# Sixteen-block rows of a five-pass graph kernel: the first four rows of the last pass interleaved with the pass before it

## The chip, the cores and the metric

One core of a Trainium2 chip runs one program. The metric is the device time of one execution in microseconds (us). Three runs of the kernel before gave a median of 3148.3 us (3147.44 to 3149.32).

## The reference, cut to what matters

x is 8192 x 64, adj is 8192 x 8192, both float32. Four layers follow each other, each on h = max(layernorm(x), 0) and each added to x:

```python
h = relu(ln(x)); x = x + adj @ (h * keep / 0.9)
h = relu(ln(x)); x = x + relu(concat([h, adj @ h / max(deg, 1)]) @ W.T)
h = relu(ln(x)); x = x + 1 - 0.1 * h - 0.01 * sum(h * (adj @ h), axis=1)
h = relu(ln(x))
w = adj * adj
for W, b in ((W0, b0), (W1, b1), (W2, b2)):
    h = (w @ h) @ W.T + b
x = x + h
```

So adj is multiplied three times as it stands and three times squared, and each product needs the whole result of the one before. adj has 268 MB and doesn't fit in SBUF, so it is read from HBM again and again.

## The kernel before, in words

**Blocks and passes.** adj is cut into 16 x 16 blocks of 512 x 512 (1 MB, held as 128 partitions x 4 tiles x 512). A visit (`Visit`, line 62) loads one block (r, j) and multiplies it with the vectors h of column block j into the sum of row r. Five passes s = 1 to 5 make 256 + 136 + 136 + 136 + 136 = 800 visits. Rows of the passes go up or down in turn (`ORDER`, line 34). A visit that is `paired` serves the product that is being made and the next one in one load: while a row of the fourth pass is made, the columns whose row of the fourth is complete can already be multiplied for the fifth. What is left for a pass is then only the other triangle. The fourth pass makes the second squared product, from row 15 down to row 0, row r from columns r to 15. The fifth makes the third, row r from columns r down to 0, also from row 15 down, and adds what the fourth kept for it.

**Vectors.** h3, h4, h5 (`needs`, line 195) are the inputs of the three squared products. Column j of h4 is there when row j of the third pass is done, column j of h5 when row j of the fourth is done, each after a chain of steps.

**One visit on the engines.** Work is ordered by phases; a visit of the fourth or fifth pass has one. SyncE loads the block into one of NA = 5 buffers `adj`, once the visit five places back has let its buffer go (lines 485 to 495). ScalarE squares all 128x2048 in place (L774 in the fourth, L766 in the fifth).
- A fourth-pass block is split: `hi` is a rounded copy of 3 of its 4 tiles, made by ScalarE (L781) in every other squared phase and by VectorE (L895) in the others (line 246), `lo` is the rest, made by VectorE (L902). `split_block` (line 599) then runs a matmul of the fourth tile as float32 ("direct"), six with `hi` and three with `lo`. There are NH = 2 buffers of `hi` and `lo`. The block buffer is free after the direct matmul and after `lo`.
- A fifth-pass block is `whole`: `half_block` (line 574) multiplies its four tiles as float32 with 64 columns of weights each, in the two halves of the array by turns. The block buffer is free when its last matmul is done (line 490). VectorE has nothing to do with it. In the trace all these matmuls carry line 568, and a float32 one shows as two records.

**PSUM.** Six banks hold the open sums of rows (`_banks`, line 297), two more the turned results. One row of the fourth takes one bank ("pair": own sum in the lower half, the sum for the fifth in the upper), one row of the fifth takes one ("lone").

**Order of the fourth.** `middle_visits` (line 111) is a planner with estimates of block costs: it takes at each step the visit that can start first, the lowest row first, opens a row if a bank is free and keeps one for the first unfinished row. It starts with `free` banks, and two more after 7 us (line 125). `final_visits` (line 163) lists the fifth row by row. Where both are followed out, the fourth starts with the diagonal blocks of six rows: (14,14), (13,13), (12,12), (15,15), (11,11), (10,10), then (14,15), and so on. Phases are numbered from 0; the fourth has phases 784 to 919, the fifth 920 to 1055.

**Steps at the end of a row** (`_steps`, line 257). A row of the fourth ends with: take (VectorE L945 adds the lower half to the part kept earlier, into `lhs`; ScalarE L803 keeps the upper half), turn (TensorE, L704), split (VectorE L998, L863, L865, L866 write h5). A row of the third has the longer chain take, turn (L687 and the products of "outer"), split, keep (ScalarE L820), outer, dots. A row of the fifth: take (ScalarE L806), turn (16 short matmuls), add (VectorE L968). `PACES` (line 49) gives the distances in phases at which the steps are queued, the widest that still puts them ahead of the phase that first needs the result; with no room they are all queued in the row's last phase. Each engine executes its instructions in the order of the phases: first that of the block, then those of the steps.

Of the kernel before, what the change touches and what calls it, by code (L numbers as in the profile page):

```python
# [17 lines left out]
ACC_BANKS = 6  # L18
# [15 lines left out]
ORDER = {1: ASCENDING, 2: DESCENDING, 3: ASCENDING, 4: DESCENDING, 5: DESCENDING}  # L34
# [20 lines left out]
RELEASE_US = 7.0  # L55
LATENCY = {1: 10.0, 2: 16.0, 3: 7.0, 4: 6.0}
PAIRED_US = {2: 5.2, 3: 5.2, 4: 2.95}
DIAGONAL_US = {2: 3.4, 3: 5.7, 4: 3.4}
BANKS_OF_ROW = {2: (1, 1), 3: (2, 0), 4: (1, 0)}


class Visit:


    def __init__(self, s, r, j, paired, whole=False):
        self.s, self.r, self.j, self.paired, self.whole = s, r, j, paired, whole
        self.plain = s in (1, 2, 3)
        self.square = s >= 3 or s == 2 and paired
        self.phases = []
# [25 lines left out]
def first_visits():  # L95
    window = 3
    out = []
    for j in range(NB):
        out += [Visit(1, r, j, False, r == 0) for r in range(window) if r <= j]
    for r in range(1, NB):  # L100
        ahead = [Visit(1, r + window - 1, j, False) for j in range(r + window - 1, NB)]
        paired = [Visit(1, r, j, True, r > LAST_SPLIT_ROW) for j in range(r)]
        first = min(len(ahead), 4)
        out += ahead[:first]
        spread = [((k + 0.5) / max(len(ahead) - first, 1), v) for k, v in enumerate(ahead[first:])]
        spread += [((k + 1.0) / len(paired), v) for k, v in enumerate(paired)]
        out += [v for _, v in sorted(spread, key=lambda item: item[0])]
    return out


def middle_visits(s):

    order = ORDER[s]
    out = []
    own_ready = {i: 0.0 for i in range(NB)}
    own_ready[0] = LATENCY[s - 1]  # L120
    next_ready = {}
    left = {i: [i] + list(range(i)) for i in range(NB)}
    held = {i: 0 for i in range(NB)}
    whole = sum(BANKS_OF_ROW[s])
    free, releases = ACC_BANKS - 2, [(RELEASE_US, 2)]
    t = 0.0
    while any(left.values()):
        first = min(i for i in left if left[i])
        closed = [i for i in range(NB) if not held[i]]
        candidates = [(i, c) for i in range(NB) if held[i] for c in left[i] if c == i or c in next_ready]  # L130
        candidates += [(i, c) for i in closed[:2] for c in left[i] if c == i or c in next_ready]
        best = None
        for i, c in candidates:
            at = max(t, own_ready[c], next_ready[c] if c != i else 0.0)
            opens = BANKS_OF_ROW[s][0] * (not held[i]) if c == i else whole - held[i] if i else 0
            if c == i == 0:
                opens = whole
            kept = 0 if i == first else whole - held[first]
            have = free + sum(n for when, n in releases if when <= at)
            for when, n in sorted(releases):  # L140
                if opens and have < opens + kept and when > at:
                    at, have = when, have + n
            if opens and have < opens + kept:
                continue
            key = (at, i, c == i, c)
            if best is None or key < best:
                best = key
                taken = opens
        at, i, diagonal, c = best
        paired = not diagonal  # L150
        free += sum(n for when, n in releases if when <= at) - taken
        releases = [(when, n) for when, n in releases if when > at]
        held[i] += taken
        left[i].remove(c)
        t = at + (PAIRED_US if paired else DIAGONAL_US)[s]
        out.append(Visit(s, order[i], order[c], paired))
        if not left[i]:
            next_ready[i] = t + LATENCY[s]
            releases.append((t + RELEASE_US, held[i]))
    return out  # L160


def final_visits():
    out = []
    for r in ORDER[5]:
        out += [Visit(5, r, j, False, True) for j in range(r, -1, -1)]
    return out


class Plan:  # L170
    def __init__(self):
        self.visits = first_visits() + middle_visits(2) + middle_visits(3) + middle_visits(4) + final_visits()
        self.rows = {}
        left = {}
        for q, v in enumerate(self.visits):
            v.q = q
            left[v.s, v.r] = left.get((v.s, v.r), 0) + 1
        for v in self.visits:
            left[v.s, v.r] -= 1
            v.ends_row = left[v.s, v.r] == 0  # L180
        for s in ORDER:
            ends = [v.r for v in self.visits if v.s == s and v.ends_row]
            for i, r in enumerate(ends):
                self.rows[s, r] = Row(s, r, i)
        self.order = {s: [r for i, r in sorted((w.i, w.r) for w in self.rows.values() if w.s == s)] for s in ORDER}
        self._phases()
        self._steps()
        self._splits()
        self._banks()
        self._turned()  # L190
# [868 lines left out]
```

## Time and profile before

| | |
|---|---|
| runs | 3148.3 us median, 3147.44 to 3149.32 |
| profiled execution | 3146.16 us |
| its span, first to last instruction | 3144.3 us |
| TensorE busy (matmul) | 3042.2 us, 97% |
| VectorE busy | 2251.6 us, 72% |
| ScalarE busy | 1999.9 us, 64% |
| HBM read | 851.74 MB, 274 GB/s over the span |
| mean granted TensorE clock | 0.998 of full |

The span is cut into 40 slices of 78.6 us on the page. The fourth pass begins at 2352 us (slice 30) and its last block ends at 2785.5 us (slice 36); the fifth fills the rest. "DMA" is the busy share of the 16 DMA engines. "PEld" is the load of weights on TensorE, and idle time of an engine stands with the one that released it.

### The profile page before, as it was taken

The numbers are of one execution on the slowest core, as the hardware profiler recorded it, in microseconds if no ns is written. First come the engines' busy times: TensorE is split into PE (matmuls) and PEld (weight loads), VectorE is DVE, ScalarE is ACT, GpSimd is POOL, SyncE is SP. The second block draws the span as 40 slices with busy tenths as digits, with TensorE's granted clock in tenths as the row PEclk, the third lists the DMA queues.
The fourth block names the chain that finished last, engine by engine and source line by source line (L and its number), as shares of the span: only waits on it lengthen the run. The fifth ranks groups of instructions, "written<-read, shape, count | busy, mean of one in ns | idle before, by whom it ended". The sixth has DMA issues, their size and how long they took to land. (4 is left out here: it accounts for less than half of the span.)

```text
span 3144.3 us, 31517 instructions
## 1 busy us (share of the span) xinstructions
PE 3042.2 (97%) x11297; PEld 1898.1 (60%) x11297; DVE 2251.6 (72%) x2958; ACT 1999.9 (64%) x1420; POOL 137.0 (4%) x183
## 2 busy tenths in 40 slices
PE   8999999999999999999999999999999999988887
PEld 4666655544456666666666676676666666742223
DVE  8767788888789888888877778878887787730000
ACT  2344433210168888777778776767667888877776
POOL 1000000000000000000011110000000000000000
PEclk9999999999999999999999999999999999999999
DMA  9899988888845555555545555555567889999997
GB/s 358 347 350 343 340 328 325 316 298 306 299 175 194 203 207 204 208 205 205 203 173 189 192 192 203 192 190 199 196 216 286 331 339 346 343 378 421 421 420 325
DMA packets 124074, 862.20 MB, mean 274 GB/s; under 512 B 15437, under 2 KB 15886, under 8 KB 21518
## 3 DMA queue, kind: packets, MB, share of 16 engines
q1 hardware_dynamic: 115200, 838.91, 71.2%
q0 software_dynamic: 6912, 18.88, 1.7%
q10 hardware_dynamic: 1806, 2.39, 0.2%
q8 instruction: 89, 1.46, 0.2%
q14 instruction: 67, 0.55, 0.0%
HBM read 851.74 MB, written 8.39 MB: 274 GB/s over the span
## 5 line engine op out<-in xcount | busy, mean ns | idle before, releaser
L902 DVE TENSOR_TENSOR lo<-adj,hi 128x1536 fp32r<-128x1536 f32 (+1 forms) x850 | 1425.0, 1681 | 415.7 <-ACT hi L781 396.2
L568 PE MATMUL ps<-hi,h 128*128 128x512 f32 (+1 forms) x4068 | 1403.3, 473 | 2.9 <-ACT hi L781 2.9
L781 ACT ACTIVATE hi<-adj 128x1536 fp32r<-128x1536 f32 (+1 forms) x667 | 933.4, 1401 | 711.9 <-PE ps L568 593.4
L568 PE MATMUL ps<-adj,h_whole 128*128 128x512 f32 (+1 forms) x2112 | 1084.1, 596 | 2.1 <-DVE h L866 1.3
L568 PEld LDWEIGHTS ps<-hi,h 128*128 128x128 f32 (+1 forms) x4068 | 766.2, 190 | 526.9 <-issue 392.5
L774 ACT ACTIVATE adj<-adj 128x2048 f32<-128x2048 f32 x392 | 739.2, 1901 | 1.7 <-PE ps L568 1.2
L568 PE MATMUL ps<-lo,h 128*128 128x512 f32 (+1 forms) x2418 | 704.7, 396 | 6.9 <-DVE lo L902 5.0
L568 PE MATMUL ps<-adj,h_raw 128*64 128x512 f32 (+1 forms) x1500 | 575.3, 602 | 74.2 <-ACT adj L766 59.6
L568 PEld LDWEIGHTS ps<-lo,h 128*128 128x128 f32 (+1 forms) x2418 | 451.7, 188 | 129.5 <-DVE lo L902 26.1
L568 PEld LDWEIGHTS ps<-adj,h_whole 128*128 128x128 f32 (+1 forms) x2112 | 376.0, 184 | 152.7 <-issue 95.5
L568 PEld LDWEIGHTS ps<-adj,h_raw 128*64 128x64 f32 (+1 forms) x1500 | 195.8, 161 | 380.6 <-issue 246.8
L766 ACT ACTIVATE adj<-adj 128x2048 f32<-128x2048 f32 x136 | 259.3, 1909 | 79.2 <-DMA adj<-adj_in 78.3
L968 DVE TENSOR_TENSOR xb<-ps,xb 128x256 f32<-128x256 f32 x16 | 6.8, 425 | 340.2 <-PE ps L568 340.2
L895 DVE TENSOR_SCALAR hi<-adj 128x1536 fp32r<-128x1536 f32 x183 | 180.3, 985 | 34.6 <-ACT adj L774 26.3
L917 DVE TENSOR_TENSOR total<-total,adj 128x1024 f32<-128x1024 f32 x105 | 128.1, 1220 | 5.3
L918 DVE TENSOR_TENSOR total<-total,adj 128x1024 f32<-128x1024 f32 x105 | 128.6, 1225 | 3.6
L759 ACT ACTIVATE std<-var 128x4 f32<-128x4 f32 x64 | 12.7, 198 | 147.7 <-DVE var L849 147.7
L531 POOL DMA_DIRECT2D x_s<-xb x48 | 26.5, 553 | 1439.9 <-DVEq L960 719.4
L796 ACT ACTIVATE tall<-ps 128x512 f32<-128x512 f32 x16 | 9.6, 598 | 89.0 <-PE ps L568 88.7
L524 POOL TENSOR_TENSOR xb<-xb,dots 128x256 f32<-128x256 f32 x16 | 31.6, 1975 | 691.4 <-DVE dots L1014 691.4
L844 DVE BATCH_NORM_STATS2 stats<-xb 128x6 f32<-128x64 f32 x256 | 38.5, 213 | 4.2 <-DMA xb<-x_in 1.7
L803 ACT ACTIVATE partial<-ps 64x512 f32<-64x512 f32 x16 | 9.5, 594 | 50.1 <-DVE lhs L945 43.2
(89 smaller groups left out, 890.6 us busy)
## 6 DMA issues: line engine op xcount, KB each, us to landing
adj<-adj_in SPq DMA_DIRECT2D x800, 1024.0 KB, 4.9
x_s<-xb POOLq DMA_DIRECT2D x48, 128.0 KB, 2.6
xb<-x_s POOLq DMA_DIRECT2D x48, 128.0 KB, 4.5
xb<-x_in POOLq DMA_DIRECT2D x32, 128.0 KB, 5.2
u<-u_in ACTq DMA_DIRECT2D x8, 256.0 KB, 7.1
out<-xb POOLq DMA_DIRECT2D x16, 128.0 KB, 5.4
wide<-wide_in ACTq DMA_DIRECT2D x1, 96.0 KB
w<-w_in ACTq DMA_DIRECT2D x1, 64.0 KB
```

Of the source, the lines that this page charges most:

```text
L524: nc.gpsimd.tensor_tensor(x, x, dots[:, :].unsqueeze(2).broadcast_to([P, TB, D]), ALU.add).then_inc(x_shifted, 1)
L531: pool.dma_start(out_d[r] if s == 5 else x_s[r], xb[:, n % NX, :, :]).then_inc(x_stored[n % NX], 16)
L568: return nc.tensor.matmul(out, st, moving, start=start, stop=False, skip_group_check=True)
L759: nc.scalar.activation(std[:, :], var[:, :], ACT.Sqrt).then_inc(std_ready, 1)
L766: nc.scalar.activation(adj[:, slot, :, :], adj[:, slot, :, :], ACT.Square).then_inc(squared, 1)
L774: nc.scalar.activation(adj[:, slot, :, :], adj[:, slot, :, :], ACT.Square).then_inc(squared, 1)
L781: nc.scalar.activation(hi[:, z % NH, 0:ph.tiles, :], adj[:, slot, 0:ph.tiles, :], ACT.Copy).then_inc(hi_act, 1)
L844: last = nc.vector.bn_stats(stats[:, t, :], src[:, t, :])
L895: nc.vector.tensor_scalar(hi[:, z % NH, 0:ph.tiles, :], adj[:, slot, 0:ph.tiles, :], 1.0, None, ALU.mult).then_inc(hi_dve, 1)
L902: nc.vector.tensor_tensor(lo[:, z % NH, 0:ph.tiles, :], adj[:, slot, 0:ph.tiles, :], hi[:, z % NH, 0:ph.tiles, :].bitcast(F32), ALU.subtra ...
L917: link(nc.vector.tensor_tensor(total[:, :, :], total[:, :, :], a, ALU.add))
L918: link(nc.vector.tensor_tensor(total[:, :, :], total[:, :, :], b, ALU.add))
```

## The change

`EARLY_ROWS = 4` takes four of the planner's banks away in the fourth pass, so that two rows of it can be open at a time. `last_visits` walks along the fourth's new order. From three fourth-pass visits after the one that ended row j (`LAST_LAG`), the blocks (r, j) of r = 15, 14, 13, 12 may be placed, one after at least every second fourth-pass visit (`EARLY_GAP`). What has not been placed by the end follows as before. There are 58 blocks in those four rows (16 + 15 + 14 + 13).

```diff
--- before.py
+++ after.py
@@ -58,6 +58,10 @@
 DIAGONAL_US = {2: 3.4, 3: 5.7, 4: 3.4}
 BANKS_OF_ROW = {2: (1, 1), 3: (2, 0), 4: (1, 0)}
 
+EARLY_ROWS = 4
+LAST_LAG = 3
+EARLY_GAP = 2
+
 
 class Visit:
 
@@ -122,7 +126,7 @@
     left = {i: [i] + list(range(i)) for i in range(NB)}
     held = {i: 0 for i in range(NB)}
     whole = sum(BANKS_OF_ROW[s])
-    free, releases = ACC_BANKS - 2, [(RELEASE_US, 2)]
+    free, releases = ACC_BANKS - 2 - (EARLY_ROWS if s == 4 else 0), [(RELEASE_US, 2)]
     t = 0.0
     while any(left.values()):
         first = min(i for i in left if left[i])
@@ -160,16 +164,31 @@
     return out
 
 
-def final_visits():
+def last_visits():
+
     out = []
+    left = {r: list(range(r, -1, -1)) for r in ORDER[5]}
+    made, gap = {}, 0
+    fourth = middle_visits(4)
+    for n, v in enumerate(fourth):
+        out.append(v)
+        if all(u.r != v.r for u in fourth[n + 1:]):
+            made[v.r] = n
+        waiting = [(r, j) for j in made if n >= made[j] + LAST_LAG for r in ORDER[5][:EARLY_ROWS] if j in left[r]]
+        gap += 1
+        if waiting and gap >= EARLY_GAP:
+            r, j = waiting[0]
+            left[r].remove(j)
+            out.append(Visit(5, r, j, False, True))
+            gap = 0
     for r in ORDER[5]:
-        out += [Visit(5, r, j, False, True) for j in range(r, -1, -1)]
+        out += [Visit(5, r, j, False, True) for j in left[r]]
     return out
 
 
 class Plan:
     def __init__(self):
-        self.visits = first_visits() + middle_visits(2) + middle_visits(3) + middle_visits(4) + final_visits()
+        self.visits = first_visits() + middle_visits(2) + middle_visits(3) + last_visits()
         self.rows = {}
         left = {}
         for q, v in enumerate(self.visits):
```

## Rows read from the trace of the kernel before

**Rows 1.** The page: three lines of the span in 40 slices
```profile
PEclk9999999999999999999999999999999999999999
DMA  9899988888845555555545555555567889999997
GB/s 358 347 350 343 340 328 325 316 298 306 299 175 194 203 207 204 208 205 205 203 173 189 192 192 203 192 190 199 196 216 286 331 339 346 343 378 421 421 420 325
```

**Rows 2.** Busy time in stretches: PE, PEld, DVE, ACT, POOL, PEclk, DMA share, GB/s
```profile
2352.00:2442.00 90.00, 88.14 (x347) 55.21 (x347) 64.17 (x72) 67.95 (x45) 3.00 (x5) 1.00 0.78 291
2442.00:2785.00 343.00, 342.34 (x1299) 236.84 (x1298) 263.70 (x216) 291.24 (x178) 0.00 (x0) 1.00 0.91 341
2755.00:2760.00 5.00, 5.00 (x20) 3.52 (x19) 4.36 (x4) 4.77 (x3) 0.00 (x0) 1.00 1.01 401
2850.00:3050.00 200.00, 164.45 (x744) 53.26 (x744) 2.98 (x7) 153.99 (x86) 7.53 (x14) 1.00 1.01 421
900.00:2100.00 1200.00, 1190.55 (x4630) 822.53 (x4630) 988.88 (x1254) 935.12 (x665) 68.59 (x78) 1.00 0.55 196
```

**Rows 3.** Who waited for whom, 2796 to 3100: us, times, longest
```profile
PEld ps L568 <- ACT adj L766: 120.7, 87, 1.9
...
ACT adj L766 <- DMA adj<-adj_in: 71.7, 108, 2.0
```

**Rows 4.** Order of time in the fourth, two direct matmuls: start, us, engine, line
```profile
2599.45 1.02 PE L568 MATMUL ps<-adj,h_whole 128*128 128x512 f32 x2
...
2602.40 1.02 PE L568 MATMUL ps<-adj,h_whole 128*128 128x512 f32 x2
```

**Rows 5.** Groups of instructions, 2442 to 2785, ScalarE and VectorE
```profile
L774 ACT ACTIVATE adj<-adj 128x2048 f32<-128x2048 f32 x111 | 205.9, 1899 | 0.1
L781 ACT ACTIVATE hi<-adj 128x1536 fp32r<-128x1536 f32 x56 | 83.2, 1487 | 23.7 <-PE ps L568 22.8
L803 ACT ACTIVATE partial<-ps 64x512 f32<-64x512 f32 x9 | 5.3, 593 | 26.9 <-DVE lhs L945 19.9 <-PE ps L568 6.9
...
L902 DVE TENSOR_TENSOR lo<-adj,hi 128x1536 fp32r<-128x1536 f32 x112 | 196.4, 1758 | 59.9 <-ACT hi L781 57.1 <-PE ps L568 0.9
L895 DVE TENSOR_SCALAR hi<-adj 128x1536 fp32r<-128x1536 f32 x55 | 52.7, 959 | 16.0 <-ACT adj L774 13.0 <-DVE h L866 1.0 <-PE ps L568 0.5
L945 DVE TENSOR_TENSOR lhs<-ps,partial 64x512 f32<-64x512 f32 x9 | 6.1, 680 | 0.2
```

**Rows 6.** Order of time from the fourth's end into the fifth
```profile
2785.55 0.20 PEld L568 LDWEIGHTS ps<-adj,h_raw 128*64 128x64 f32 x4 [0.40 <-issue]
...
2787.32 1.45 PE L568 MATMUL ps<-adj,h_raw 128*64 128x512 f32 x5
...
2789.14 1.10 PE L704 MATMUL ps<-wl,lhs 65*128 65x64 f32 x8
...
2790.28 0.36 DVE L998 TENSOR_SCALAR h_raw<-ps 128x192 f32<-128x192 f32 x1 [3.93 <-PE ps L704]
...
2791.07 0.36 DVE L866 TENSOR_TENSOR h<-ps,h 128x192 fp32r<-128x192 f32 x1
...
2796.25 1.91 ACT L766 ACTIVATE adj<-adj 128x2048 f32<-128x2048 f32 x1 [2.01 <-DMA adj<-adj_in]
```

**Rows 7.** Order of time from the third's end into the fourth
```profile
2351.75 0.39 PE L565 MATMUL ps<-zeros 128*128 128x512 bf16 x1
...
2354.95 1.09 PEld L687 LDWEIGHTS ps<-wl,lhs 65*128 65x128 f32 x8
...
2358.03 0.10 PEld L565 LDWEIGHTS ps<-zeros 128*128 128x128 bf16 x1
...
2426.54 1.10 PE L568 MATMUL ps<-adj,h_whole 128*128 128x512 f32 x2 [0.34 <-ACT adj L774]
```

**Rows 8.** Order of time near the fifth's end: the 16 matmuls of a row's turn
```profile
3126.38 0.97 PEld L568 LDWEIGHTS ps<-wide,lhs 128*128 128x128 f32 x8 [0.81 <-issue]
...
3128.45 0.20 PEld L568 LDWEIGHTS ps<-adj,h_raw 128*64 128x64 f32 x4
```

## The prediction, made before the change was run

> **What bounds the kernel now.** I began with the slices of the page [rows 1]. The reader is to see the DMA lines go from about 200 GB/s in the middle to some 340 in the fourth pass and 421 in the fifth, under a clock that stays at its full level (2.4 GHz) throughout; so the clock is no term here. Then the stretches [rows 2]. From 2442 to 2785, the fourth, TensorE is busy 342.34 of 343 us and the DMA engines 0.91 at 341 GB/s. From 2850 to 3050, the fifth, DMA is at 1.01 and 421 GB/s while TensorE is busy 164 of 200 us. The waits say the same: in the fifth TensorE waits 120.7 us for the square and the square 71.7 us for its block to land [rows 3]. So the fourth is bound by TensorE, the fifth by DMA, and each leaves some of the other's resource idle. That is what the change can use.
>
> **Price of a block where it stands now.** A block is 1.0486 MB, at 421 GB/s 2.49 us. In the fourth, block 804 starts at 2426.54 [rows 7] and the fifth's first at 2785.55 [rows 6]: 116 blocks in 359.0 us, 3.095 each, with all turns and small waits; two direct matmuls of neighbouring blocks lie 2.95 apart [rows 4].
>
> **Price of a fifth-pass block among the fourth's.** Nothing runs so in this trace; the nearest rows are the blocks at the junction, where the squares are ahead of TensorE. One takes 1.77 us there (2785.55 to 2787.32), two take 3.59 to the next matmuls of another kind [rows 6]. I add 0.2 for changing to 64-column weights and back (the load row at 2785.55 shows 0.40 of idle time ahead of it) and take 2.0. Ends: 1.77, and 2.49 if such a block still waits for its data; nothing below 1.77, since TensorE's work is the same.
>
> **Is there room for it?** Take two fourth blocks and one fifth, TensorE 2 x 3.095 + 2.0 = 8.19 us. DMA needs 3 x 2.49 = 7.47. ScalarE needs three squares and one copy, 2 x 1.90 + 1.91 + 1.49 = 7.20, and with a keep of 0.59 per row still under 7.4. VectorE needs 2 x 1.76 + 0.96 = 4.5 [rows 5, 6]. The alternation of `hi` between the two engines goes by the count of squared phases, and the fifth's count too: pairs come as VectorE, ScalarE, then ScalarE, VectorE, half each as before. All fit under TensorE, DMA at 91%, ScalarE at 90%. SyncE waits in order, five visits back. A fourth block frees its buffer some 0.9 us after its matmuls begin, a fifth block only after all 1.8. Laid out by hand, each load is issued about three to four blocks ahead of its use, 8 us or so; two outstanding loads and a square of 1.9 us fit in that. No VectorE instruction is added.
>
> **Step 1, the opening: two open rows instead of six.** I followed the planner of the diff and the queue of each step. The fourth now begins (15,15), (14,14), (14,15), (13,15), fifth (15,15), (13,13), (13,14), fifth (15,14), and so on. Two things are exposed. First, column 15 of h4 is needed by the very first block, so all steps of the third's last row are queued in its last phase. Now their products stand between diagonals (2354.95 to 2358.03) [rows 7] with other blocks prepared. After: the turn ends near 2355.7, ScalarE's keep waits for it, and only behind it comes the first square: 2356.4 + 1.90 + 0.96 + 1.76 + 0.7 for the last three matmuls, end near 2361.9, where 2355 was possible. Second, row 15's own take is in its last phase too: 0.68 for VectorE, 0.59 for ScalarE, then square, copy and `lo` in series, next block done at 2369.2. Its split (L998 to L866, 1.15 us [rows 6]) is behind that `lo`, so (14,15) starts at 2370. Continued with the durations of [rows 5], each block waiting for ScalarE until row 11, I get to phase 809 at 2441.9, with 18 fourth and 8 fifth blocks done. Before, 20 fourth blocks were done at 2426.54, so 25.0 by 2441.9. Seven fourth blocks are missing, 7.0 x 3.095 = 21.5; eight of the fifth are in hand, 8 x 2.49 = 19.9. Step 1: +1.6. Ends: -8, if half of the waits of this chain don't come about, and +12, if those of the rows before row 11 go on for two rows more.
>
> **Step 2, the middle.** Of the 58 early blocks, 8 are done by then, 46 stand among the fourth's remaining 118, and by the same order 4 are left behind the last one (column 0 needs row 0 of the fourth). 46 x (2.0 - 2.49) = -22.5. Ends -33 (1.77) and 0 (2.49). Banks: a row of the fourth takes the bank of the row two before it, given back some ten phases earlier, so none is waited for.
>
> **Step 3, the junction.** Row 0's take, turn and split are all in the fourth's last phase, and the next block needs their result. TensorE stands still for 0.68 + about 1.1 + 1.15 and the hand-overs, 3.5 us; now it has blocks of the fifth to do (turn at 2789.14, split at 2790.28) [rows 6]. Then four rows end within four blocks: four turns of 2.07 us of TensorE time (3126.38 to 3128.45) [rows 8] in eight blocks of 1.8. Before, rows were spread so that the DMA pace hid their turns. What counts is when DMA becomes the bound: the seventh block landed 10.7 us after the fourth's end before (2796.25) [rows 6], so the tenth by 18.2; laid out in the same way, the tenth after lands at 23. Step 3: +5. Ends 0 and +10. From there the same blocks at the same DMA pace, the same end.
>
> **The sum.** +1.6 - 22.5 + 5 = -16 us. The sum is against the profiled execution, 3146.2 us (span 3144.3 and 1.9 around it), which is 2.1 under the median; the difference goes onto the median: 3148.3 - 16 = 3132. Less than 0.2%, 6.3 us, is about what a measurement of this kernel can't tell from no change, so "same" is 3142.0 to 3154.6.
>
> **A rule against it.** The trace first: the core draws 421 GB/s for 200 us on end [rows 2], so the mixed stretch may ask for 3 x 1.0486 MB in 8.19 us, 384 GB/s. The Trainium skill, "DMA: Bandwidth & Descriptors", section "Where 436 GB/s comes from", says that for transfers between HBM and SBUF the HBM side binds, at about 358 GB/s for a core. By that rule three blocks would take 8.79 us, step 2 would lose 46 x 0.60 = 28 us more, and the sum would be +12; this trace's 421 disagrees with it, and the sum goes by the trace.
>
> **The rivals.**
> *A, slower: in a mix, loads cost the DMA engines more, and DMA becomes the bound.* From 900 to 2100 they are busy 0.55 of the time for 196 GB/s [rows 2], 356 GB/s at a full share, 2.94 us a block. If that is the price while ScalarE, VectorE and TensorE all work, three blocks take 8.83 us instead of 8.19, 46 x 0.64 = +29: 3161. It decides from where 16 us are lost, at (8.19 + 0.35) / 3 = 2.85 us a block, 368 GB/s. Against it: 401 GB/s at 1.01 from 2755 to 2760, within the fourth [rows 2], and the share at low rates may hold idle time of engines with a single load outstanding. 0.10. On contention the Trainium skill, "SBUF — State Buffer", section "Who interferes with whom", says DMA never contends with compute engines; by this rule rival A doesn't happen, and that 5 us stretch agrees, a short one.
> *B, the middle gains little.* Ordered queues of three nearly full engines don't overlap as their sums do; ScalarE at 90%, waiting for `hi` buffers in between, comes late and each early block costs 2.3 or more. 46 x 0.3 = +14: 3146, no change. For: TensorE lost up to 1 us per four blocks in the opening before. Against: the square has 6 us of lead in my layout. 0.17.
> *C, the opening is dearer.* The serial chain of take, turn, split under two open rows goes on to row 9; step 1 becomes +20: 3150. 0.11.
> *D, slower: ScalarE becomes the bound.* Its queue is in order (a keep waits for VectorE's take, a copy for a free `hi`, and the next square is behind either); if this costs it 1.4 us beside its 7.4, three blocks take 8.8 us. 46 x 0.6 = 28, 3160. It decides from 8.54 us. Against: before, with 5.3 of each 6.2 us in use, its waits for `hi` cost TensorE next to nothing [rows 2, 5]. 0.06.
> *E, the change doesn't bite:* the planner puts 54 of 58 blocks ahead of the fourth's end by the order I followed, so this is out, under 0.01.
> *Forecast:* 3132 as summed, with its own range of 3118 to 3143: 0.56.
>
> **Numbers.** Range 3116 to 3153: below it lies little more than the lower bounds together (-8 - 33 = 3107 without a junction), above it A and D and part of C. Faster: the forecast without its upper edge, 0.55, and half of B, 0.08, and part of C, 0.03: 0.66. Same 0.17, slower 0.17.
>
> **What would show each step.** Block spacing in the middle: two fourth blocks and one fifth in 8.0 to 8.4 us, DMA at 375 to 395 GB/s, TensorE still over 97%. TensorE idle of some 15 us or more between 2352 and 2440, waiting for squares and for h5, and phase 809 near 2442. The fourth's last block some 114 us later than 2785.5, near 2899, a bubble of 3 to 4 us behind it, then a fifth at 421 GB/s again. The prediction is wrong if the mix holds DMA under 370 GB/s at a share near 1 (A), if ScalarE is busy without gaps there (B, D), or if TensorE waits go on past 2450 (C).

## The result and the profile after

The changed kernel took 3140.62 us in the median of 12 runs (3135.95 to 3152.96), the kernel before beside it 3147.56 (12 runs, 3145.62 to 3152.02). The ratio is 0.9979, with a 95% interval from 0.9970 to 0.9989: by this ratio 6.6 us faster, between 3.5 and 9.4. The forecast was 16 us. The profiled execution took 3138.24 us, its span 3136.4, so it lies 2.4 under its median; the account below is made on it. Against the profiled execution before, 3146.16, it is 7.9 less.

Three lines of the page's 40 slices of the kernel after, against [rows 1]:

```profile
PEclk9999999999999999999999999999999999999999
DMA  9899988888855555555545555555557999999998
GB/s 359 346 351 342 340 329 328 316 297 303 300 182 197 195 208 204 208 205 204 203 173 195 191 187 206 192 201 194 200 200 275 371 376 379 384 364 374 369 419 330
```

The fourth's 341 GB/s have become 364 to 384, and the stretch at full rate is short. The stretches of [rows 2] after (busy time of PE, PEld, DVE, ACT, POOL, then granted clock, DMA share, GB/s):

```profile
2352.00:2442.00 90.00, 83.28 (x322) 45.94 (x324) 52.69 (x63) 67.12 (x44) 3.06 (x5) 0.94 0.77 290
2355.00:2360.00 5.00, 2.71 (x8) 0.79 (x7) 3.26 (x7) 2.50 (x2) 1.97 (x3) 0.68 0.01 3
2360.00:2365.00 5.00, 4.22 (x12) 2.09 (x12) 2.09 (x2) 0.19 (x1) 0.70 (x2) 0.63 0.44 177
2365.00:2370.00 5.00, 3.70 (x13) 1.55 (x13) 1.11 (x1) 4.94 (x4) 0.40 (x1) 0.71 0.31 113
...
2450.00:2890.00 440.00, 437.23 (x1666) 255.35 (x1663) 266.22 (x218) 375.64 (x223) 0.00 (x0) 1.00 0.96 373
2910.00:2915.00 5.00, 5.00 (x18) 1.73 (x14) 0.00 (x0) 3.34 (x3) 0.00 (x0) 0.68 0.27 70
2950.00:3050.00 100.00, 82.03 (x376) 27.26 (x374) 1.70 (x4) 75.99 (x44) 4.28 (x8) 1.00 1.01 419
```

The middle keeps TensorE at 99% and DMA at 0.96 at once. The opening has less TensorE work, and its clock is between its two levels there: it falls towards the lower, 1.2 GHz, and falls again at 2910. Both are new: before, no 5 us window from 2355 to 2375 or around the fourth's end was under 1.00.

**Where the time went.** Each fourth block ends with its group of `lo` matmuls, so blocks can be counted in the trace; a block is taken as done 0.70 us after this group's start. The last of the third and the 18th of the fourth, before and then after:

```profile
2351.07 0.84 PE L568 MATMUL ps<-lo,h 128*64 128x512 f32 x3
...
2418.11 0.86 PE L568 MATMUL ps<-lo,h 128*128 128x512 f32 x3
```
```profile
2350.90 0.84 PE L587 MATMUL ps<-lo,h 128*64 128x512 f32 x3
...
2440.82 0.86 PE L587 MATMUL ps<-lo,h 128*128 128x512 f32 x3
```

From the third's end (2351.8 before, 2351.6 after):

```
us from the third's end       before   after
18 fourth blocks done           67.1    89.9   (and 7 early blocks)
fourth's last block done       433.7   554.2   (and 54 early blocks)
from there to the last instr.  358.9   230.7
sum                            792.6   784.9
```

With the prices that the prediction used (3.095 a fourth block, 2.49 a removed one) this gives the steps. Opening, to the end of the eighth early block at 89.9 + 1.8 = 91.7: before, 20 + (91.7 - 74.7) / 3.095 = 25.5 fourth blocks were done, 7.5 x 3.095 - 8 x 2.49 = **+3.3** (forecast +1.6). Middle: 554.2 - 91.7 - 118 x 3.095 = 97.3 for 46 early blocks, 2.12 each, 46 x (2.12 - 2.49) = **-17.2** (forecast -22.5). Junction and rest: 230.7 - 358.9 + 54 x 2.49 = **+6.3** (forecast +5). Sum -7.6.

The opening in order of time, PE alone (start, us, line):

```profile
2352.52 1.10 PE L706 MATMUL ps<-wl,lhs 65*128 65x64 f32 x8 [0.78 <-DVE lhs L959]
...
2355.48 0.39 PE L584 MATMUL ps<-zeros 128*128 128x512 bf16 x1
2358.16 1.97 PE L587 MATMUL ps<-adj,h_whole 128*64 128x512 f32 x2 [2.29 <-ACT adj L793]
2360.06 2.82 PE L587 MATMUL ps<-hi,h 128*64 128x512 f32 x6
2362.68 1.31 PE L587 MATMUL ps<-lo,h 128*64 128x512 f32 x3
...
2367.39 1.97 PE L587 MATMUL ps<-adj,h_whole 128*64 128x512 f32 x2 [1.30 <-ACT adj L793]
```

The first fourth block waits for the square that is behind the third's keep, 2.29 us. Then its matmuls take longer: the group of two takes 1.97 us and the group of six 2.82. The same groups at the full clock, before:

```profile
2358.36 1.08 PE L568 MATMUL ps<-adj,h_whole 128*64 128x512 f32 x2
2359.36 1.60 PE L568 MATMUL ps<-hi,h 128*64 128x512 f32 x6
```

One early block in the middle:

```profile
2506.14 1.02 PE L587 MATMUL ps<-adj,h_whole 128*128 128x512 f32 x2
2506.59 1.96 PE L587 MATMUL ps<-hi,h 128*128 128x512 f32 x6
2508.39 0.86 PE L587 MATMUL ps<-lo,h 128*128 128x512 f32 x3
2509.18 1.50 PE L587 MATMUL ps<-adj,h_raw 128*64 128x512 f32 x5
...
2510.53 1.66 PE L587 MATMUL ps<-adj,h_whole 128*64 128x512 f32 x3
2511.62 1.96 PE L587 MATMUL ps<-hi,h 128*128 128x512 f32 x6
```

A `hi` group starts 0.45 behind its direct matmul, so the next fourth block begins at 2511.17, 5.03 after 2506.14. Less the 2.95 of [rows 4], the early block takes 2.07 to 2.08 of TensorE with nothing waited for. The waits from 2450 to 2890 (us, times, longest):

```profile
ACT adj L793 <- DMA adj<-adj_in: 32.8, 31, 3.1
...
PEld ps L587 <- ACT adj L793: 11.7, 22, 1.2
PEld ps L587 <- DVE lo L921: 6.1, 13, 0.6
PEld ps L587 <- ACT hi L800: 5.3, 8, 1.0
```

Squares of the fourth now wait for their load, 31 times; before, there was no such wait in the fourth's middle. The reader is to see that the waits of TensorE's weight loads behind it are short and many. Of the matmuls' own row only 440 - 437.23 = 2.8 us are idle.

### The profile page after: what moved, and what is told of

It reads as the page before. It is cut to its first block and busy times, and to the rows that moved or that the text cites. A ratio compares the mean times of both kernels' runs of the same rounds, so it can differ in the third digit from the quotient of the medians.

```text
span 3136.4 us, 31512 instructions
## 1 busy us (share of the span) xinstructions
PE 3054.0 (97%) x11293; PEld 1895.5 (60%) x11293; DVE 2253.2 (72%) x2957; ACT 2001.3 (64%) x1421; POOL 136.8 (4%) x183
## 5 line engine op out<-in xcount | busy, mean ns | idle before, releaser
L550 POOL DMA_DIRECT2D out<-xb x16 | 8.7, 544 | 750.1 <-DVEq L989 750.1
```

The source lines that it names most:

```text
L550: pool.dma_start(out_d[r] if s == 5 else x_s[r], xb[:, n % NX, :, :]).then_inc(x_stored[n % NX], 16)
```

## The experiments

All are edits of the changed kernel. The diffs are cut to the lines that matter; `EARLY_FROM` is 16, `EARLY_MOST` 51 in experiment 6 and 50 in 8 and 9, `BATCH` 2 or 4, and `plan.last4` is the number of the fourth's last visit. Ratios are to the kernel before, measured beside them. "Sum" is the time from the third's end to the last instruction in the profile, 792.6 before and 784.9 changed; it leaves out what happens ahead of the change, which moves by some us from run to run (below). The stages move too: a second profile of the changed kernel (taken with experiment 4) has 552.6 us from the third's end to the fourth's end and 231.8 behind it, where the first has 554.2 and 230.7; the sums are 784.4 and 784.9. Differences of 2 us in one stage are not told apart by single profiles.

**1. Are the loads the bound of the middle?**

```diff
-                sp.dma_start(adj[:, v.q % NA, :, :], adj_d[v.r * NB + v.j]).then_inc(adj_loaded[v.q % NA], 16)
+                early = v.s == 5 and v.q < plan.last4
+                k, cut = (1, P) if early else (TB, R)
+                sp.dma_start(adj[:, v.q % NA, 0:k, 0:cut], adj_d[v.r * NB + v.j][:, 0:k, 0:cut]).then_inc(
+                    adj_loaded[v.q % NA], 16)
```

> Of each of the 54 early blocks that stand ahead of the fourth's last only 128 of its 2048 columns are loaded (the sums of these rows are of other data; everything else is done as in the changed kernel), so the middle asks DMA for a third less. Theory: an early block costs what TensorE needs, 2.07 us of the 2.11 to 2.2 that its price comes to in the middle; the third's end to the fourth's end shrinks from 554.2 us by at most 8. Rival (DMA is the bound of the mix): it shrinks by 15 us or more, to 539 or less.

One run, 3131.56 us, the profiled one. Third's end to fourth's end 548.2 instead of 554.2, 6.0 less (4.4 less than in the second profile of the changed kernel); sum 777.3. By the same account an early block costs 1.98 instead of 2.12. From 2500 to 2850, the changed kernel and this one:

```profile
2500.00:2850.00 350.00, 348.69 (x1325) 203.83 (x1324) 212.10 (x170) 298.15 (x177) 0.00 (x0) 1.00 0.96 377
```
```profile
2500.00:2850.00 350.00, 349.55 (x1341) 207.58 (x1340) 213.53 (x172) 298.48 (x178) 0.00 (x0) 1.00 0.77 279
```

A quarter of the traffic is gone and the pace is 1% better. TensorE is the bound; loads that land late cost 4.4 to 6 us on top, about 0.1 a block.

**2. Is ScalarE's queue the bound?**

```diff
-                        nc.scalar.activation(adj[:, slot, :, :], adj[:, slot, :, :], ACT.Square).then_inc(squared, 1)
+                        k = 1 if v.s == 5 and v.q < plan.last4 else TB
+                        nc.scalar.activation(adj[:, slot, 0:k, :], adj[:, slot, 0:k, :], ACT.Square).then_inc(squared, 1)
```

> ScalarE squares one of the four tiles of each of the 54 early blocks (the other three enter as they are), which gives it 1.4 us each. Theory: TensorE is the bound, third's end to fourth's end 554.2 us less at most 8. Rival (ScalarE's ordered queue is the bound): 15 us less or more, 539 or below.

One run, 3141.76 us. Third's end to fourth's end 552.6, 1.6 less, which is what the second profile of the changed kernel has without any edit; sum 785.1. By the 37th fourth block it was 2.8 ahead (168.0 for 170.8) and lost part of that again. ScalarE is busy 254.62 us here instead of 298.15, and waits for loads instead:

```profile
ACT adj L795 <- DMA adj<-adj_in: 66.1, 46, 5.1
```

The same row of the changed kernel in this stretch has 26.0. ScalarE sets nothing in the middle.

**3. The narrow opening alone.**

```diff
-        if waiting and gap >= EARLY_GAP:
+        if False and waiting and gap >= EARLY_GAP:
```

> The fourth has two open rows, but no block of the fifth is moved. Theory: the narrow opening costs what the changed kernel loses there, 7.4 fourth blocks x 3.095 = 23 us, less up to 17 us of the TensorE time of the eight early blocks that are not there: 6 to 23 us slower than before, 3154 to 3170, with TensorE waiting for ScalarE and for h5 between rows. Rival: the opening is free, 3148.

3156.09 us (7 runs), ratio 1.0026, interval 1.0016 to 1.0037: 7.6 us over the 3148.53 beside it, within the expected span, near its lower end. In the profile the fourth takes 442.1 instead of 433.7, +8.4. By the 18th block it is 11.5 late (78.6 against 67.1), by the 37th 8.3 (138.4 against 130.1): the old opening, too, has slow rows at its end. The changed kernel has 7 early blocks in that stretch and needs 89.9, so each cost only (89.9 - 78.6) / 7 = 1.6 us, less than the 1.77 of such a block in a row of its kind: they partly fill the waits.

**4. The clock in the opening, twice.**

```diff
                             clear(bank)
+                            for _ in range({15: 10, 14: 6}.get(v.r, 0) if s == 4 else 0):
+                                clear(bank)
```

> Sixteen extra matmuls of zeros (10 and 6) stand where TensorE is idle in the opening, ahead of rows 15 and 14. Theory: the idle time behind the third's last turn lets the granted clock fall (0.63 to 0.71 from 2355 to 2370 in the changed kernel), and that costs 3 to 4 us of the opening; with the idle time filled the clock stays at 1.00 there, the fourth pass ends 3 to 4 us earlier and the median is near 3137. Rival: the opening is set by the chain over ScalarE and VectorE, TensorE's speed is hidden in it, and the median stays at 3140.6.

3136.37 us (5 runs), ratio 0.9965, 0.9954 to 0.9977. The clock stayed at 1.00 in the opening, but the 18th block came at 88.3, only 1.6 earlier, which didn't fit a median 4 us lower. So it was run again, with the changed kernel beside it:

> The changed kernel once more, beside the next one on the same chip: ratio 0.998 to the kernel before, about 3141.

> The extra matmuls of zeros once more. Its profile showed only 1.6 us of gain by the eighteenth block though its median was 4 lower. Theory: the clock's fall in the opening costs 1.6 to 4 us by how long it lasts in a run: median 2 to 4 us below that of the changed kernel beside it. Rival: the two medians differ by less than 1 us, and the difference before was spread.

3141.32 (11 runs, ratio 0.9978, 0.9970 to 0.9987) and 3140.97 (11 runs, 0.9980, 0.9971 to 0.9989). The rival holds: the first difference was spread. The 18th block came at 89.6 and 88.4, and in this profile the extra matmuls didn't keep the clock up throughout (0.78 and 0.88 in two windows of 5 us). The clock's fall costs 1.2 to 1.6 us in a profile of the opening, and no difference of the medians that these runs can tell.

**5. A wide opening.** Six rows open at the start; the first four banks that come free go to the fifth.

```diff
-    free, releases = ACC_BANKS - 2 - (EARLY_ROWS if s == 4 else 0), [(RELEASE_US, 2)]
+    free, releases = ACC_BANKS - 2, [(RELEASE_US, 2)]
+    owed = EARLY_ROWS if s == 4 else 0
...
-            releases.append((t + RELEASE_US, held[i]))
+            if owed:
+                owed -= 1
+            else:
+                releases.append((t + RELEASE_US, held[i]))
...
+        if n < EARLY_FROM:
+            waiting = []
```

> The fourth opens with six rows as before; only the banks of its first four finished rows go to the fifth, so all 54 early blocks are still placed, the first one from phase 801 on. Theory: the opening under two open rows costs 2.9 us net, and the 8 early blocks that move from it into the middle gain 8 x (2.49 - 2.12) = 3: median near 3135, ratio 0.996. Rival: the opening costs nothing net (its waits were filled by early blocks), then the ratio stays at 0.998.

3135.51 us (5 runs), ratio 0.9954, 0.9941 to 0.9967; sum 780.5, 4.4 under the changed kernel, where 2.9 + 3 was expected. The 18th block comes at 68.6 with one early block, against 67.1 with none before: the opening costs nothing any more. The fourth's last block is done at 547.1 instead of 554.2, 7.1 earlier, early blocks and all; 2.8 of that are lost behind it, where the clock fell again in this profile (see experiment 6).

**6. The junction filled.** Three blocks of column 1 are kept for it.

```diff
-        if waiting and gap >= EARLY_GAP:
+        if waiting and gap >= EARLY_GAP and sum(map(len, left.values())) > 136 - EARLY_MOST:
...
+    for r in ORDER[5][:EARLY_ROWS]:
+        out += [Visit(5, r, j, False, True) for j in left[r] if j]
+        left[r] = [j for j in left[r] if not j]
```

> Three early blocks of column 1 are held back and stand between the fourth's last block and those of column 0. Theory: the junction costs 6.3 us, of which the stall behind the last row (TensorE idle 1 us and 1.5 us, then a granted clock of 0.68) is 4 to 5; with the stall filled it comes back, less 3 x 0.37 for the three blocks: median near 3137, no fall of the clock near 2910. Rival: DMA is the bound from there on and had the blocks loaded anyway, so the stall is caught up: 3140.6.

3138.24 us (12 runs), ratio 0.9973, 0.9964 to 0.9982; sum 781.4, 3.5 less. By the medians alone the gain over 3140.62 isn't clear, since the intervals overlap; the profile shows where it comes from. The changed kernel behind its last fourth block:

```profile
2905.10 0.84 PE L587 MATMUL ps<-lo,h 128*64 128x512 f32 x3
2905.98 0.68 DVE L964 TENSOR_TENSOR lhs<-ps,partial 64x512 f32<-64x512 f32 x1 [3.53 <-PE ps L587]
2906.72 1.10 PE L723 MATMUL ps<-wl,lhs 65*128 65x64 f32 x8 [0.77 <-DVE lhs L964]
...
2908.65 0.36 DVE L885 TENSOR_TENSOR h<-ps,h 128x192 fp32r<-128x192 f32 x1
2909.29 2.30 PE L587 MATMUL ps<-adj,h_raw 128*64 128x512 f32 x5 [1.47 <-ACT adj L785]
```

and this kernel:

```profile
2901.78 0.84 PE L591 MATMUL ps<-lo,h 128*64 128x512 f32 x3
2902.55 1.50 PE L591 MATMUL ps<-adj,h_raw 128*64 128x512 f32 x5
...
2904.42 1.10 PE L727 MATMUL ps<-wl,lhs 65*128 65x64 f32 x8
2905.88 1.50 PE L591 MATMUL ps<-adj,h_raw 128*64 128x512 f32 x5 [0.36 <-ACT adj L789]
```

Take, turn and split now run beside a block, the idle times of 0.77 and 1.47 are gone but for 0.36, and five matmuls take 1.50 again, not the 2.30 under the lower clock.

The clock's part in this can't be credited to the edit, though. Eight profiles (the changed kernel twice, experiments 1, 2, both of 4, 5 and 7) have the same unfilled junction, with the same two idle times. In four of them the clock fell behind it (the changed kernel's two, 2 and 5), in the other four (1, both of 4, and 7) it stayed at 1.00. The first profile of experiment 4:

```profile
2905.80 1.10 PE L725 MATMUL ps<-wl,lhs 65*128 65x64 f32 x8 [0.78 <-DVE lhs L966]
2908.38 1.47 PE L587 MATMUL ps<-adj,h_raw 128*64 128x512 f32 x5 [1.47 <-ACT adj L787]
```

From the fourth's last block to the last instruction the four with the fall take 230.7 to 233.4 us, the four without 229.0 to 230.0, on average 2.6 less. So the junction at full clock costs what was forecast for step 3, and the fall comes on top where it happens.

**7. Pairs.**

```diff
-        if waiting and gap >= EARLY_GAP:
-            r, j = waiting[0]
-            left[r].remove(j)
-            out.append(Visit(5, r, j, False, True))
+        if len(waiting) >= BATCH and gap >= EARLY_GAP * BATCH:
+            for r, j in waiting[:BATCH]:
+                left[r].remove(j)
+                out.append(Visit(5, r, j, False, True))
             gap = 0
```

> The early blocks come two at a time, after at least four of the fourth's. Theory: an early block costs 2.07 us of TensorE's own time, of which about 0.3 is for changing to 64-column weights and back (1.77 in a run of them), so pairs cost 1.9 each: about 46 x 0.17 = 8 us less, median near 3133. Rival: DMA sets the pace of the middle (share 0.96, 2.85 us a block at its worst), then pairs gain nothing, and lose some us if two blocks that hold their buffers to the end stand side by side: 3140 to 3148.

3133.41 us (5 runs), ratio 0.9958, 0.9946 to 0.9970; sum 777.5, 7.4 less. A pair in its profile:

```profile
2572.00 0.86 PE L588 MATMUL ps<-lo,h 128*128 128x512 f32 x3
2572.79 1.50 PE L588 MATMUL ps<-adj,h_raw 128*64 128x512 f32 x5
...
2574.56 1.45 PE L588 MATMUL ps<-adj,h_raw 128*64 128x512 f32 x5
...
2576.94 1.98 PE L588 MATMUL ps<-hi,h 128*128 128x512 f32 x6
```

The second block starts 1.77 after the first, the next fourth block at 2576.94 - 0.45 = 2576.49; from 2572.00 + 0.70 that is 3.79 for two, 1.89 each instead of 2.08. Of the 7.4 us about 5.9 lie ahead of the fourth's end (4.3 against the second profile of the changed kernel); the other 1.5 lie behind it, where the clock didn't fall in this profile, and are not the pairs' doing.

**8. All three together.**

> Six-row opening, early blocks in pairs, four blocks of column 1 held back for the junction. Theory: the three savings lie in different stretches and add up: from the third's end to the last instruction 792.5 us before, 784.8 changed, less 4.2 (opening), 4.5 (pairs, 44 blocks x 0.1), 3.4 (junction): 772.7, a median near 3128, ratio 0.9937. Rival: they share one cause, the DMA pace, and the sum stays at that of the best single one, 777: 3132.

3129.05 us (5 runs), ratio 0.9944, 0.9931 to 0.9958, the fastest version here. Sum 772.1 where 772.7 was expected, 5.4 under that of the pairs alone. The three savings lie in different places and add up within what single profiles tell apart; by the medians alone this version and the pairs are not told apart, since their intervals overlap.

**9. Fours.** As before, with `BATCH = 4`.

> As the kernel with all three edits, but early blocks four at a time after eight of the fourth's. Theory: the change of weights is paid once per group, so TensorE's share of a block falls by another 0.3/4 = 0.07 us, 48 x 0.07 = 3.5 us: 3125.5. Rival: a group of four whole blocks holds four of the five buffers to their end (each is free only after its last matmul), the fourth blocks behind it land late, and it is slower than pairs, 3132 or more.

3135.63 us (5 runs), ratio 0.9959, 0.9947 to 0.9972; sum 778.8, 6.7 over the pairs of experiment 8 (the intervals of the two ratios overlap a little). The gain of 3.5 didn't come, and the time is the rival's. Third's end to fourth's end has grown from 538.7 to 546.1 with two more early blocks, which explain some 4 of it. Who VectorE and TensorE wait for from 2500 to 2850:

```profile
DVE lo L933 <- ACT hi L812: 114.3, 42, 10.7
...
PEld ps L599 <- ACT hi L812: 9.5, 14, 1.2
PEld ps L599 <- DVE lo L933: 8.2, 16, 0.7
...
PE ps L599 <- ACT adj L805: 4.7, 4, 1.6
```

TensorE runs dry behind a group of four. In one place the rows show the whole chain, late load, late square, idle TensorE:

```profile
2625.45 1.45 PE L599 MATMUL ps<-adj,h_raw 128*64 128x512 f32 x5
...
2630.03 1.91 ACT L805 ACTIVATE adj<-adj 128x2048 f32<-128x2048 f32 x1 [2.30 <-DMA adj<-adj_in]
...
2632.08 1.10 PE L599 MATMUL ps<-adj,h_whole 128*128 128x512 f32 x2 [1.60 <-ACT adj L805]
```

That it is the buffers which four whole blocks keep to their end fits this place, but wasn't taken apart: over the whole stretch ScalarE waits less for loads here (23.5 us) than with the pairs of experiment 8 (28.9), so the grouping of ScalarE's and VectorE's work may have its part.

## Why the prediction was right in direction and twice too large

**What bounds each pass, and the trade.** Right. Both resources are nearly full in the mix, and a block of the fifth costs less there than at the end.

**The price of an early block, 2.0.** This is the step that failed: it measured 2.12, which makes 5.3 of the 8 us that the profiled account is short. Two parts of it were sized too small. The change to 64-column weights and back was put at 0.2; an early block alone takes 2.07 to 2.08 where one in a row takes 1.77, so it is about 0.3. And "all fit under TensorE" was taken to mean that loads cost nothing, because their sum is smaller. DMA was busy at 0.96, not 0.91, and loads that land a little late cost 4.4 to 6 us, about 0.1 a block (experiment 1). The two together are more than 0.12. With the loads cut a block came to 1.98, counted against fourth blocks of 3.095 that hold small waits of their own; that early blocks fill part of these is likely, and not shown. For ScalarE the sentence held (experiment 2). The range of the term, 1.77 to 2.49, held it.

**Step 1, +1.6.** Measured +3.3. The order and the chain came as followed: 18 fourth blocks and 8 early ones by 2443.3, 2441.9 foreseen. Left out was the clock. "The clock is no term here" read the rows of before, while the change makes TensorE idle 2.29 us behind a run of short matmuls; the clock fell. In the profiles of experiment 4 that is 1.2 to 1.6 us by the 18th block, close to the whole miss of this step. The forecast of 15 us of TensorE idle time was too high (6.7 of 90, beside matmuls drawn out by the clock).

**Step 3, +5.** Measured +6.3. The stall is the 3.5 us foreseen (2905.10 + 0.70 to 2909.29); what was not foreseen is the clock behind it, under which the first group takes 2.30 instead of 1.50. In the four profiles where the clock did not fall there, this step comes to +4.6 to +5.6: the +5 fits a junction at full clock, and the clock is what it left out.

**The sum.** A gain of 8 is what remains of 134.5 us taken from the end, less 120.5 by which the fourth takes longer, less 6.3: an error of 0.12 in the 2.0, 46 times over, is a third of the forecast. The last block of the fourth came at 2905.8, foreseen near 2899; its delay of 120.5 instead of some 113.5 holds all of the miss but the 1.3 of step 3. All three steps missed the same way. The signs named for them mostly came as said: 2 x 3.095 + 2.12 = 8.31 us for two blocks and one (8.0 to 8.4), TensorE at 99%, a stall of 3.5 us. DMA at 373 GB/s was just under its 375.

**The rule against it.** The middle ran at 373 GB/s for 440 us and the fifth at 419. The Trainium skill's 358 GB/s for a core ("DMA: Bandwidth & Descriptors", "Where 436 GB/s comes from") disagrees with both rows. By the same page, section "Measured (HBM→SBUF, 128 partitions, SWDGE, issued from GpSimd)", that figure of the Trainium skill holds with both cores of an HBM domain streaming, and one core runs here.

**The rivals.** A (loads dearer in a mix) was half right and sets no pace. By the busy share a load does cost more there, 373 GB/s at 0.96 against 419 at 1.01 in the fifth, but the mix runs at 373 GB/s where A had 356, and cutting the loads gave 6 us of the 29. Of D nothing was found (experiment 2). B named the right weakness, lateness between nearly full queues, but the wrong queue, and at about 0.1 a block rather than 0.3. C priced the narrow opening at +20; it is +3.3 with early blocks in it and about +8 without (experiment 3).

## What to carry to other kernels

Moving blocks bound by DMA among blocks bound by TensorE pays the difference of the two prices, and that difference is small: price the inserted block with its change of weights (2.08 alone, 1.89 in pairs), and put something on top once a second resource is over 90% full (here about 0.1 us on 2, 5%). Look for what the move takes at its edges; here accumulators taken away too early, and a last row with nothing behind it, ate over half of the gain, and both were had back by order alone. Where the edges make TensorE wait, allow for a fall of its clock even if the trace of before shows it full, and look at more than one profile before crediting an edit with its absence.

## What the runs showed of the hardware

- **The clock can fall after short idle times.** In the changed kernel TensorE was idle 2.29 us behind a turn, and the granted clock was 0.68, 0.63 and 0.71 in the next windows of 5 us. A fall between 2355 and 2375 is in all seven profiles with the narrow opening and no extra matmuls, and in none of the three with the wide one (two of these have one near 2435). With extra matmuls of zeros the clock stayed at 1.00 in one profile and fell to 0.78 in another.
- **The same idle times don't always do it.** Behind idle times of 0.77 and 1.47 us at the junction the clock fell in four profiles (0.68 in a window of 5 us in the changed kernel's first) and stayed at 1.00 in four others, with the same blocks behind it and the same idle times. What decides between the two is not shown.
- **Its falls move from run to run.** A fall between 1610 and 1675, where neither the change nor an edit touches anything, is in the profiles of several of these kernels and not in that of before. The third pass ended anywhere from 2351.3 us (no such fall in that profile) to 2358.4 (with one). The changed kernel's runs spread over 17 us (clock 0.992 to 0.997), those of before over 6.4. Parts of one profile, measured from a common event, told apart what medians could not, down to about 2 us.
